# Mixer: even and odd heads' rows in two blocks, three pairs of row transfers, the turned norm copied by VectorE, four projections ahead of a quarter of the products

## The diff under test

Each part's rows are ordered in `cum_parts` with the even heads first and the odd heads behind them, so one transfer brings both blocks of a part to partitions `part` and `64 + part`; a sequence has six transfers of 16 rows in place of twelve of 8. The weights, biases and head masks are laid out to fit, on the host. The copy of the turned second norm to XT goes from ScalarE (after its exps and the silu table load) to VectorE (after the sixteenth masked product, ahead of the scan that makes cum). On TensorE the third quarter of `intra` goes from the end of a sequence to behind the projections B0, B2, B4 and B6 of the next.

```diff
--- before.py
+++ after.py
@@ -68,6 +68,11 @@
 W_N = W_BLA + 1
 
 
+def row_of(h):
+
+    return (h % 2) * (MH // 2) + h // 2
+
+
 def mixer_phase(nc, memory, signals, shared, x, wm, rows, consts, loads, loaded):
 
 
@@ -162,7 +167,7 @@
     xT_full, xnT_done = counted("xT_full", 1), counted("xnT_done", 1)
     la_full, la_done, cum_done = counted("la_full", NT), counted("la_done", NT), counted("cum_done", 1)
     part_done = counted("part_done", 4)
-    rest_done, rows_done = counted("rest_done", 2), counted("rows_done", 16 * 12)
+    rest_done, rows_done = counted("rest_done", 2), counted("rows_done", 16 * 6)
     xb_done, xs_done = counted("xb_done", 1), counted("xs_done", 1)
     bc_done, gate_full, gate_done = counted("bc_done", 2 * PAIRS), counted("gate_full", 1), counted("gate_done", 1)
     start_done, fade_done = counted("start_done", 1), counted("fade_done", 1)
@@ -212,10 +217,10 @@
     producers = {
         "pe": [gate_full, xT_full, la_full, diff_full, g_full, y_full, i_full, o_full, x1T_full],
         "act": [norm_done[0]["csq"], xnT_done, la_done, xs_done, bc_done,
-                start_done, fade_done, decay_done, bt_done, xT2_done],
+                start_done, fade_done, decay_done, bt_done],
         "dve": [norm_done[n][k] for n in range(2) for k in ("mean", "centred", "ve", "xn")]
                + [norm_done[1]["csq"], part_done, gate_done, cum_done, rest_done, xb_done, ag_done,
-                  xf_done, delta_done, state_done, mix_done, x1_done],
+                  xf_done, delta_done, state_done, mix_done, x1_done, xT2_done],
         "pool": [norm_done[0]["rstd"], norm_done[1]["rstd"], plus_done, causal_done, from_gate_done],
         "sp": [rows_done],
     }
@@ -278,10 +283,9 @@
                 sp.dma_start(X1[:, NT:2 * NT, :], x[1].rearrange("(t p) d -> p t d", p=P)).then_inc(s_x, 16)
             for part, k in enumerate((1, 3, 4)):
                 has(sp, part_done, s, k)
-                for e in range(2):
-                    of, at = cum_parts[32 * part + e:32 * part + MH:2, :], NS * e + part
-                    sp.dma_start(of_i[at:at + 1, :, :], of).then_inc(rows_done[1], 16)
-                    sp.dma_start(of_j[at + 3:at + 4, :, :], of).then_inc(rows_done[1], 16)
+                of = cum_parts[32 * part:32 * part + MH, :]
+                sp.dma_start(of_i[part:P:NS, :, :], of).then_inc(rows_done[1], 16)
+                sp.dma_start(of_j[part + 3:P:NS, :, :], of).then_inc(rows_done[1], 16)
             if not before:
                 for t in range(2, NB):
                     sp.wait_ge(s_x, 16 * t)
@@ -411,7 +415,10 @@
                     at = (W_B if k == "B" else W_C) + p * P
                     filled(pe.matmul(bank[:, :], w_whole[r, at:at + P], xnT[r, :], start=True, stop=True), name)
 
-            project("B0 B2 B4 B6 B1 B3")
+            project("B0 B2 B4 B6")
+            if before:
+                intra(BATCHES - 2, s - 1)
+            project("B1 B3")
             if before:
                 intra(BATCHES - 1, s - 1)
             bank = ring_wait_free(pe, "X", s)
@@ -506,7 +513,7 @@
                     log_a_of(s + 1)
                 if before and k == TURN_AT:
                     turn_second(s - 1, after)
-                if k in (3, 5, 7):
+                if k in (3, 5) or k == 7 and not after:
                     intra((k - 3) // 2, s)
 
         def last_quarter():
@@ -536,10 +543,6 @@
                 r = slice(32 * c, 32 * c + MH)
                 act.activation(log_a[:, c * P:(c + 1) * P], psI[r, c * P:(c + 1) * P], ACT.Identity,
                                bias=w_rest[r, W_BLA - W_SPLIT:W_BLA - W_SPLIT + 1]).then_inc(la_done[1], 1)
-
-        def second_norm(s):
-            has(act, x1T_full, s)
-            act.activation(XT[:, bass.ds(s * T, T)], psI[:, :], ACT.Copy).then_inc(xT2_done[1], 1)
 
         def first():
             squares(0)
@@ -596,11 +599,7 @@
                     log_a_of(s + 1)
                 if after and k == MH // 2 - 1:
                     act.activation(silu_first[:, :], w_rest[:, W_BB - W_SPLIT:W_BB - W_SPLIT + 1], ACT.Silu)
-                if before and k == TURN_AT:
-                    second_norm(s - 1)
-
         over_sequences(act, first, body, early)
-        return {"turn": lambda: second_norm(NB - 1)}
 
     def gpsimd(pool, early):
         credit(pool, "pool")
@@ -707,6 +706,10 @@
             has(dve, o_full, s)
             dve.tensor_tensor(X1[:, bass.ds(s * NT, NT), :], psI[:, :].rearrange("p (t d) -> p t d", d=D),
                               x_plus[:, :].rearrange("p (t d) -> p t d", d=D), ALU.add).then_inc(x1_done[1], 1)
+
+        def second_norm(s):
+            has(dve, x1T_full, s)
+            dve.tensor_copy(XT[:, bass.ds(s * T, T)], psI[:, :]).then_inc(xT2_done[1], 1)
 
         def second_squares(s):
             has(dve, norm_done[1]["centred"], s)
@@ -816,6 +819,8 @@
                     run_states(s)
                 if k == 6:
                     take_states(s)
+                if before and k == TURN_AT:
+                    second_norm(s - 1)
                 if after and k == 7:
                     cumulate(s + 1)
                 step_of(early, k)
@@ -835,7 +840,7 @@
         over_sequences(dve, first, body, early)
         return {"combine": combined, "out": lambda: add_output(NB - 1), "sums": summed,
                 "squares": squared, "variance": lambda: norm(1, NB - 1, 2),
-                "norm": lambda: norm(1, NB - 1, 3)}
+                "norm": lambda: norm(1, NB - 1, 3), "turn": lambda: second_norm(NB - 1)}
 
     return {"sync": sync, "tensor": tensor, "scalar": scalar, "gpsimd": gpsimd, "vector": vector, "freed": freed,
             "last_use": last_use, "own_bank": own_bank,
@@ -1856,8 +1861,7 @@
         @block.scalar
         def _(act):
             early, main, ends_of = layers["scalar"](act)
-            ends = mixer["scalar"](act, early)
-            ends_of |= {(0, 1, 1, "C"): ends["turn"]}
+            mixer["scalar"](act, early)
             main()
 
         @block.gpsimd
@@ -1872,7 +1876,7 @@
             early, main, ends_of = layers["vector"](dve)
             ends = mixer["vector"](dve, early)
             ends_of |= {(0, 0, 0, "C"): ends["combine"], (0, 0, 1, "B"): ends["out"], (0, 0, 1, "end"): ends["sums"],
-                        (0, 0, 2, "end"): ends["squares"], (0, 0, 3, "end"): ends["variance"], (0, 1, 0, "end"): ends["norm"]}
+                        (0, 0, 2, "end"): ends["squares"], (0, 0, 3, "end"): ends["variance"], (0, 1, 0, "end"): ends["norm"], (0, 1, 1, "end"): ends["turn"]}
             main()
 
 
@@ -1892,7 +1896,7 @@
     head = np.arange(D) // CH
     for part in range(3):
         for h in range(MH):
-            r = 32 * part + h
+            r = 32 * part + row_of(h)
             c[r, C_NAT:C_NAT + D] = head == h
             c[r, C_HEADS + h], c[r, C_HEADS + MH + h] = 1, -1
     for r in range(P):
@@ -1937,14 +1941,15 @@
         wm[r, W_B + pc:W_B + pc + NS] = xbc[h, CH:CH + NS].T
         wm[r, W_C + pc:W_C + pc + NS] = xbc[h, CH + NS:].T
         wm[r, W_G + h * CH:W_G + (h + 1) * CH] = a[n + "W_gate"][h].T
-        wm[r, W_LA + h] = a[n + "W_logA"][h, 0]
+        wm[r, W_LA + row_of(h)] = a[n + "W_logA"][h, 0]
         half = slice((h % 2) * NS, (h % 2) * NS + NS)
         wm[half, W_BB + h // 2] = bxbc[h, CH:CH + NS]
         wm[half, W_BC + h // 2] = bxbc[h, CH + NS:]
     wm[:, W_O:W_O + D] = a[n + "W_out"].T
     wm[:, W_BG] = a[n + "b_gate"].reshape(D)
     for c in range(NT):
-        wm[32 * c:32 * c + MH, W_BLA] = a[n + "b_logA"][:, 0]
+        for h in range(MH):
+            wm[32 * c + row_of(h), W_BLA] = a[n + "b_logA"][h, 0]
     rows = np.stack([bxbc[:, 0:CH].reshape(D), a[n + "b_out"]])
 
     n = "L0_ffn_"
```

## The program it belongs to

```
x = inp.reshape(B, T, 16, 8)
logA = einsum('hoc,bthc->btho', W_logA, x)[..., 0] + b_logA[:, 0]
XBC = silu(einsum('hoc,bthc->btho', W_XBC, x) + b_XBC)      # X: 8, B: 64, C: 64 of each head
cum = cumsum(swapaxes(logA, 1, 2), axis=-1)
A = where(causal, exp(cum[..., :, None] - cum[..., None, :]), 0)
G = einsum('bihn,bjhn->bhij', C, B)
Y = einsum('bhij,bjhc->bihc', A * G, X)
y = (gate * Y).reshape(B, T, D) @ W_out.T + b_out
x = x + mixer(layernorm(x))
x = x + two_layers(layernorm(x))    # the second norm is what XT holds, features on partitions
```

## The kernel as it stood

| What | Value |
|---|---|
| Median of three executions | 1006.86 us |
| The profiled execution's own time | 1014.1 us |
| Its span | 1012.3 us |
| PE busy | 945.4 us (93%) |
| VectorE busy | 830.4 us (82%) |
| ScalarE busy | 708.8 us (70%) |
| GpSimd busy | 647.5 us (64%) |
| Granted TensorE clock, 50 to 172 us and 212 to 290 us | 1.00 of full speed |
| Granted TensorE clock, 172 to 212 us | 0.87 |
| Granted TensorE clock, mean of the execution | 0.978 |
| ScalarE's copy of the turned norm to XT, 8 times | 578 ns median |
| Row transfers to `of_i`, 48 times | 635 ns median on SyncE's queue |

### One profiled run, no edit

One profiled execution on the slowest core, in us unless ns is written; L12 is line 12 of the kernel. 1 busy time (PEld: TensorE's weight loads), 2 busy tenths in 40 slices (PEclk: granted clock), 3 DMA queues, 4 the chain that ended last, 5 costly groups with the idle time before them and its releaser, 6 DMA issues.

```text
span 1012.3 us, 30802 instructions
## 1 busy us (share of the span) xinstructions
PE 945.4 (93%) x12018; PEld 696.9 (69%) x12018; DVE 830.4 (82%) x1621; ACT 708.8 (70%) x1262; POOL 647.5 (64%) x509
## 2 busy tenths in 40 slices
PE   5999999999987789999999999999999999999987
PEld 2766665766665667677777776777777777777765
DVE  3578887788878988988889889888889888889863
ACT  5697787688773557677686776867767668677663
POOL 1434633643647777787787787877868778787730
PEclk9799999899997999999999999999999999999999
DMA  3400000000003101010010101001011101011000
GB/s 113 134 6 7 3 6 6 3 7 6 5 25 88 25 23 28 17 34 17 22 28 18 33 18 28 23 20 31 23 23 35 37 23 39 18 43 28 23 17 22
DMA packets 21035, 27.96 MB, mean 28 GB/s; under 512 B 3292, under 2 KB 13084, under 8 KB 20508
## 3 DMA queue, kind: packets, MB, share of 16 engines
q1 hardware_dynamic: 20892, 25.98, 10.0%
HBM read 8.18 MB, written 2.10 MB: 10 GB/s over the span
## 4 chain that ended last, share of the span: by engine, by line
PE 49%; POOL 20%; issue 11%; DVE 11%; ACT 8%; DMA 1%; SPq 0%; POOLq 0%; DVEq 0%; ACTq 0%
PE f_bank L1124 12%; POOL f_ssq L1569 8%; PE m_G L462 6%; POOL f_rot L1573 5%; PE f_bank L1309 4%; PE f_bank L1166 4%; PE f_bank L1332 3%; POOL f_rot L1560 3%; PE f_bank L1294 3%; DVE f_hT_rest L1615 2%; PE m_Y L346 2%; ACT m_CT L563 2%; PE f_bank L1286 2%; DVE f_ssq L1759 2%; PE m_diff L480 2%
## 5 line engine op out<-in xcount | busy, mean ns | idle before, releaser
L1560 POOL TENSOR_TENSOR f_rot<-f_rot,f_by_sin 128x512 f32<-128x512 f32 x128 | 169.1, 1325 | 107.1 <-DVE f_by_sin L1752 107.1
L631 POOL TENSOR_SCALAR_AFFINE_SELECT m_AG<-m_AG 128x512 f32<-128x512 f32 x128 | 97.3, 782 | 149.0 <-DVE m_AG L799 149.0
L1569 POOL TENSOR_TENSOR f_ssq<-f_ssq,half_neg 128x16 f32<-128x16 f32 x64 | 187.5, 2930 | 5.3
L1573 POOL TENSOR_TENSOR f_rot<-f_rot,f_ssq 128x1024 f32<-128x1024 f32 x64 | 122.6, 1915 | 10.0 <-POOL f_ssq L1569 1.3
L799 DVE TENSOR_TENSOR m_AG<-m_G,m_decay 128x512 f32<-128x512 f32 x128 | 82.5, 686 | 43.3 <-PE m_G L462 34.7
L1805 DVE TENSOR_REDUCE f_top<-f_bank 128x4 f32<-128x512 f32 x128 | 87.7, 686 | 21.5 <-PE f_bank L1332 21.5
L1749 DVE TENSOR_TENSOR f_rot<-f_bank,f_cos 128x512 f32<-128x512 f32 x128 | 87.5, 684 | 18.9 <-ACT f_sq L1459 18.4
L1459 ACT ACTIVATE f_sq<-f_bank 128x512 f32<-128x512 f32 x128 | 75.8, 592 | 35.0 <-PE f_bank L1124 29.2
L1472 ACT ACTIVATE f_V_here<-f_bank 128x512 f32<-128x512 f32 x64 | 38.3, 599 | 82.3 <-PE f_bank L1124 82.1
L1124 PE MATMUL f_bank<-f_wqkv_first,f_hT_first 128*128 128x512 f32 x192 | 94.8, 494 | 0.0
L1807 DVE TENSOR_TENSOR f_less<-f_bank,f_top 128x512 f32<-128x512 f32 x128 | 88.5, 692 | 4.4
(11 more groups left out here) (171 smaller groups left out, 2427.0 us busy)
## 6 DMA issues: line engine op xcount, KB each, us to landing
f_V_prev<-f_V_here SPq DMA_DIRECT2D x112, 130.0 KB, 2.3
f_w<-wf SPq DMA_DIRECT2D x2, 1557.0 KB, 7.3
X<-x SPq DMA_DIRECT2D x8, 256.0 KB, 2.8
out<-X SPq DMA_DIRECT2D x7, 256.0 KB, 3.3
m_w_whole<-wm SPq DMA_DIRECT2D x1, 1096.0 KB, 6.7
m_of_i<-m_cum_parts SPq DMA_DIRECT2D x48, 8.0 KB
m_of_j<-m_cum_parts SPq DMA_DIRECT2D x48, 8.0 KB
const<-consts SPq DMA_DIRECT2D x1, 720.0 KB, 4.5
```

The source lines that it names most:

```text
L631: pool.affine_select(ag, ag, pattern=[[0, NT], [1, P]], compare_op=ALU.is_ge, fill=0.0, base=0, channel_multiplier=-1).then_inc(causal_don ...
L1560: pool.tensor_tensor(rot[:, u % 2, part], rot[:, u % 2, part], by_sin[:, part], ALU.add).then_inc(rot_done[0], 1)
L1569: pool.tensor_tensor(rnorm[:, :], ssq_c[:, :], half_neg[:, :], ALU.pow).then_inc(rnorm_done[0], 1)
L1573: pool.tensor_tensor(heads, heads, rnorm[:, :].unsqueeze(2).broadcast_to([P, 2 * HEADS, DH]), ALU.mult).then_inc(unit_done[0], 1)
```

## Forecast, written ahead of the run

ScalarE's unbroken silus, then its table load, were taken to set the next decays' start. 2.0 us from late rows less 0.35 for the copy and 0.35 for VectorE gave 1.3 us gained: 1005.5 us, 8 in 10 between 1001.0 and 1008.5.

## Measured

Change in run time: +0.47%.

The changed kernel takes 1013.03 us (median of five executions, 1010.55 to 1015.75) against 1007.35 us of the kernel before, timed beside it (1006.24 to 1009.23). The ratio is 1.0047, with an interval from 1.0025 to 1.0070: slower by about 4.7 us by the ratio (5.7 us by the medians), where 1.3 us of gain was forecast.

The account below looks back on a forecast made before the run.

Parts of the forecast that it names:

- the four projections and the quarter of the products trading places: On TensorE before the last quarter: the same work is done in another order, so counted as zero.
- The idle time ahead of the differences: TensorE's 0.32 us wait for transfers before the difference matmuls: six transfers less remove it, and nothing from the path.
- Two late sets of rows in eight: Sequences whose differences wait long for transfers, 1.77 us in the fifth: about 1.0 us won each, 2 us together.
- The prediction's own argument for 1.0 us: Fifth sequence: 1.77 us wait, differences ending 0.5 us behind the table load's end; such a sequence wins about 1.0 us.
- A clock drop brought on by that wait: Stretch at clock 0.87 just after the late differences: if the wait brought it on, another 2 to 3 us would go.
- The copy on VectorE: Ahead of VectorE's bias addition: 0.65 us more work just uses up the slack, losing 0.05 us seven times, 0.35 us.
- ScalarE's freed time: ScalarE loses the 0.58 us copy, but the time joins its 0.41 us projection wait; later silus do not move.
- The forecast's way of becoming slower: Copy delays the chain to the spread by 0.65 us in seven sequences, nothing won back: 1011.4 us; over 0.3% slower 0.09.
- 0.35 us for a busier VectorE where the layers begin: Where the layers begin, outside the seven sequence losses: VectorE's added work costs 0.35 us more.

## Review

### Why the prediction was wrong

The forecast was a gain of 1.3 us, to 1005.5 us; the kernel became 4.7 us slower (ratio 1.0047, 1.0025 to 1.0070). In each mixer sequence, the silu stretch is the time from ScalarE's silu table load to its exp table load, and the exp stretch the time from there to the next silu table load.

- **The step that failed: the four projections and the quarter of the products trading places, counted as zero because TensorE does the same work before the last quarter.** The work is the same; the moment at which it may start is not. Of the four projections B0, B2, B4 and B6, the last two write into the PSUM banks that ScalarE's last two decays read, and the last decay frees B6's bank 0.5 us after the other three could start. Before, the third quarter of the sequence's products, which waits for nothing then, filled that time. In the changed kernel it was queued behind B6 and stood still with it. With this edit alone in the kernel before, the stretch from the silu table load to the exp table load grew from 12.36 to 12.84 us in every sequence; with B6 alone sent behind the quarter in the changed kernel it was 12.36 us again; with the quarter put back in the changed kernel it was 12.24 us, and the time was level with that before (ratio 0.9997, 0.9977 to 1.0016). This is the main cause: 3.16 us over the seven stretches, and 3.13 us with this edit alone. Most of it is B6's wait; parting the six projections in two groups takes another 0.21 us of TensorE in a sequence, of which 0.14 us is time that TensorE had waited for GpSimd's last mask before.
- In the Trainium skill, "TensorE: Matmul & The Clock Gate", section "The mechanism" under the packing of small matmuls, matmuls are said to start and end in program order, with no reordering. The traces agree: the quarter's first matmul starts at 232.14 us, as B6's last pass ends; in the kernel before, where no projection stood ahead of it, it started right behind the turned norm.
- **The idle time ahead of the differences, 0.32 us, would go and gain nothing: right.** With six transfers the first differences have no idle time ahead of them, the decays still start as the table load ends, the idle time turns up ahead of the next group (0.84 us in place of 0.45), and with that edit alone the kernel is level (ratio 1.0001, 0.9985 to 1.0017).
- **Two late sets of rows in eight would be won back, 2 us: the sets were real, the gain did not show in the time.** In the kernel before, two of its transfers took 1.56 and 1.55 us to issue in place of 0.64 us, and the differences of the fifth and the last sequence waited 1.77 and 1.24 us. It was no mishap of one execution. The traces of the two other kernels with twelve transfers have two such transfers in the same two sequences (1.33 and 1.07 us with the quarter alone moved, 1.52 and 1.43 us with the copy alone moved), and the five traces with six transfers have none. Their price can be read where the clock stayed at full speed: the fifth exp stretch took 23.06 us with a wait of 1.00 us and 24.24 us with one of 2.19 us, in place of 22.81. In both, the stretch grew by the start of the differences after the table load (0.65 and 1.83 us) less 0.40 us; by the same, an estimate, the kernel before lost 1.0 us in its fifth sequence and 0.5 us in its last, 1.5 us in place of 2. The prediction's own argument for 1.0 us was short, as it had shown the decays held for 0.5 us only. With the transfers alone the gain is at most 1.5 us by the interval and the median shows none.
- **What may have taken that gain: short drops of the clock, which the prediction did not have.** Every one of the five traces with six transfers has one or two exp stretches of 24.1 to 24.2 us in place of 22.81, each at a lowered granted clock (0.83 to 0.85 in its lowest 10 us); in the two traces with twelve transfers besides that of the kernel before the granted clock stayed at 1.00 from 50 to 270 us. With one profiled execution of each kernel this is an observation, not a cause shown.
- **A clock drop brought on by that wait, 2 to 3 us more: not borne out.** The drop in the kernel before came behind the 1.77 us wait, and that exp stretch took 27.53 us, of which the estimate above leaves 3.7 us for the clock. But with waits of 1.00 and 2.19 us at the same place the granted clock stayed at 1.00 in the two other kernels with twelve transfers, and the kernel with six transfers alone had no such wait and its clock fell twice between 130 and 240 us all the same. The view of stretches of 10 us, whose last three columns are granted clock, DMA share and GB/s, shows one of them:

```profile
130.00:140.00 10.00, 9.03 (x141) 5.65 (x131) 6.97 (x13) 9.97 (x18) 1.65 (x2) 1.00 0.02 5
140.00:150.00 10.00, 9.76 (x188) 7.92 (x188) 7.08 (x12) 6.32 (x13) 6.09 (x9) 0.83 0.01 3
```

  There 32 products took 1.80 us in place of 1.10 us, as TensorE stood at the lower of its levels, 1.2 GHz, for part of the stretch, and TensorE had been 9.03 us of 10 busy just before. That exp stretch took 24.15 us in place of 22.81.
- **The copy on VectorE would use up a slack and cost 0.05 us in a sequence, and ScalarE's freed time would gain nothing: nearly right, but the sign of the silu stretch is wrong.** By the prediction's own times the bias addition would end 0.05 us before the spread needs it, which is a slack left and no loss. It takes 0.68 us (0.65 was estimated), but delays the bias addition by only 0.44 us in the changed kernel (237.12 - 230.64 = 6.48 us behind the masked products, against 240.15 - 234.11 = 6.04 us), and the spread still waits for ScalarE's own silus. With the copy and the old order the silu stretch is 12.24 us, 0.12 us shorter than before. There GpSimd's last mask is done 0.8 us before TensorE comes to the last quarter, where before the quarter started 0.05 us behind it; the quarter starts 3.49 us after the turned norm in place of 3.63 us. The scan no longer slows that mask, as the last section shows. With the copy alone, and twelve transfers, the exp stretch gives the same time back, and a sequence takes 35.18 us against 35.17. In the changed kernel the last quarter starts 4.18 us after the turned norm, with the copy or without it, so nothing of this is seen. The forecast's way of becoming slower, this copy delaying the spread in full, is not what happened.
- **0.35 us for a busier VectorE where the layers begin: not shown by any run.** In the mixer itself nothing more is lost at the end: from the last exp table load to the end of the last mask selection it is 27.24 us before and 26.32 us after. Behind it the clock differs from trace to trace.
- **What stays open.** The stretches give 3.16 us of loss; the timings gave 4.7 us (2.5 to 7.0) and, once more on another chip, 4.2 us (2.4 to 5.9). Both intervals hold 3.16 us, and whether a further microsecond is lost elsewhere was not settled. The kernel with B6 behind the quarter has the old stretch and yet a ratio of 1.0021, with an interval (0.9998 to 1.0044) that still holds level. Executions of the kernel before alone run from 1004.85 to 1015.89 us.

### What to carry to other kernels

When work is moved on an in-order engine, equal work is no proof of equal time: list for each piece moved what frees its output buffer, and keep a piece that waits for nothing in the place where its neighbours wait. Here three of four projections could go ahead, and the fourth, with what queued behind it, cost 0.48 us in every sequence. Before a rare lateness is priced, look whether it comes at the same place in a second trace; here it did. And where the clock moves a span by more than the change does, as it did here (the slower kernel had the shorter profiled span), compare one stretch that repeats, between the same two landmarks, in every kernel: 12.24, 12.36 and 12.84 us told the kernels apart, while the timings needed an interval of 0.2% either way.

### What the runs showed of the hardware that was not expected

- **VectorE's scan slows GpSimd's mask.** In the kernel before, the scan that makes cum (two operands in SBUF) ran over the last mask selection, and the last two selections took 2.14 us together; the last one took 1.54 us, where the median of all 128 is 0.635 us:

```profile
235.53 1.54 POOL L631 TENSOR_SCALAR_AFFINE_SELECT m_AG<-m_AG 128x512 f32<-128x512 f32 x1
```

  With the copy from PSUM put ahead of the scan, the same two take 1.24 us (1.23 us with the old order of projections, in the rows below, where the scan starts 0.25 us before they end):

```profile
230.04 1.23 POOL L627 TENSOR_SCALAR_AFFINE_SELECT m_AG<-m_AG 128x512 f32<-128x512 f32 x2 [2.03 <-DVE m_AG L799]
231.02 1.32 DVE L685 TENSOR_TENSOR_SCAN m_cum<-const,m_log_a 16x512 f32<-16x512 f32 x1
```

  The Trainium skill, "SBUF — State Buffer", section "Who interferes with whom", says that a VectorE instruction with two inputs in SBUF contends with a GpSimd instruction that reads SBUF, and one with at most one such input, outside the two-port modes, does not. The traces agree on both sides: 1.54 us beside the scan, no slowdown beside the copy from PSUM.
- **A group of four small projections is as late as its last one.** With all banks free, four projections of 32 rows each take 1.14 us together (235.07 to 236.21); with one held back by 0.5 us they take 1.63 us (230.59 to 232.22). For the work queued behind them the quick three save nothing.
- **A transfer of sixteen adjacent rows is issued faster than one of eight at a stride of two.** On SyncE's queue it stands for 0.496 us (median of 24) in place of 0.635 us (median of 48), with twice the bytes. The destination changed with it, from one partition to two, and the runs do not part the two.
- **The twelve transfers have two slow ones at nearly the same place in every trace.** 1.07 to 1.56 us on SyncE's queue, in the fifth and the last sequence of all three traces with twelve transfers. With six, no transfer took more than 0.66 us. Why is open.
